# Attention with probabilities of six key tiles per head split into two fp16 parts for V's product, maxima from key and key difference, and an fp32 shift

**Profile.** The page is one execution under the profiler, slowest core; times in us unless marked ns, Lnnn a source line. Parts: engine busy times, 40 slices in busy tenths (PEclk is TensorE's granted clock), DMA queues, the critical chain, the costliest instruction groups (busy, mean ns, idle before and its releaser), DMA issues. The chain is left out here.

```text
span 1541.0 us, 23953 instructions
## 1 busy us (share of the span) xinstructions
PE 1460.8 (95%) x8765; PEld 656.0 (43%) x8765; DVE 1205.0 (78%) x2209; ACT 1048.9 (68%) x1202; POOL 568.3 (37%) x338
## 2 busy tenths in 40 slices
PE   5889999999999999999999999999999669899997
PEld 3333334333434333433433333433345346556655
DVE  5777888888888888888888888888888778855464
ACT  4766777777777777777777777777767455465564
POOL 4932433426060606243341606061000015455654
PEclk9999999999999999999999999999999869999999
DMA  1000010000000100001110000010303000000000
GB/s 38 1 8 7 8 8 8 11 8 8 8 8 8 11 8 8 8 8 8 9 10 8 8 8 8 8 11 8 62 10 108 1 1 1 2 8 1 6 7 7
DMA packets 25334, 18.08 MB, mean 12 GB/s; under 512 B 12680, under 2 KB 21136, under 8 KB 25232
## 3 DMA queue, kind: packets, MB, share of 16 engines
q1 hardware_dynamic: 25232, 16.76, 7.9%
HBM read 15.64 MB, written 1.11 MB: 11 GB/s over the span
## 5 line engine op out<-in xcount | busy, mean ns | idle before, releaser
L636 DVE TENSOR_TENSOR probs<-score_pv_ps,shift 128x512 f32<-128x512 f32 x1024 | 666.2, 686 | 199.7 <-PE score_pv_ps L501 196.2
L598 ACT ACTIVATE probs<-probs,cb 128x1024 f32<-128x1024 f32 x512 | 587.5, 1147 | 196.7 <-DVE probs L636 193.4
L499 PE MATMUL score_pv_ps<-q_hi,kc_hi 128*128 128x512 f16 x1024 | 390.6, 381 | 6.6 <-ACT shift L569 4.2
L500 PE MATMUL score_pv_ps<-q_lo,kc_hi 128*128 128x512 f16 x1024 | 389.1, 380 | 0.0
L501 PE MATMUL score_pv_ps<-q_hi,kc_lo 128*128 128x512 f16 x1024 | 389.1, 380 | 0.0
L564 ACT ACTIVATE dif_abs<-max_ps 128x1024 f32<-128x1024 f32 x248 | 251.6, 1014 | 120.9 <-PE max_ps L457 119.3
L623 DVE CUSTOM_DVE_ANT_0 dif_abs<-max_ps,dif_abs 128x1024 f32<-128x1024 f32 x248 | 301.2, 1215 | 0.8 <-ACT dif_abs L564 0.8
L513 PE MATMUL score_pv_ps<-probs,vpad 128*32 128x512 f32 x2048 | 247.9, 602 | 2.0 <-ACT probs L598 2.0
L442 POOL COPY cb<-cb_all 128x2 f32<-128x2 f32 x15 | 2.8, 185 | 626.7 <-ACT probs L598 626.6
L499 PEld LDWEIGHTS score_pv_ps<-q_hi,kc_hi 128*128 128x128 f16 x1024 | 99.8, 97 | 233.5 <-DVE probs L636 140.1
L756 POOL TENSOR_TENSOR a_lo<-a,a_hi 128x512 f16<-128x512 f32 x128 | 147.9, 1161 | 124.7 <-ACT a_hi L819 117.6
(11 more groups left out here) (194 smaller groups left out, 1435.0 us busy)
## 6 DMA issues: line engine op xcount, KB each, us to landing
shift<-shift_rows SPq DMA_DIRECT2D x60, 128.0 KB, 4.2
kc_scratch<-L_ffn_W_down SPq DMA_DIRECT2D x2, 1024.0 KB, 5.3
x<-L_attn_query SPq DMA_DIRECT2D x4, 256.0 KB, 4.1
out<-x SPq DMA_DIRECT2D x4, 256.0 KB, 2.4
shift_rows<-negmax SPq DMA_DIRECT2D x60, 1.0 KB, 3.0
taps_all<-L_attn_conv_w SPq DMA_DIRECT2D x8, 3.0 KB, 2.2
w_raw<-L_attn_Wq SPq DMA_DIRECT2D x1, 64.0 KB
w_raw<-L_attn_Wk SPq DMA_DIRECT2D x1, 64.0 KB
```

The costliest lines, as they stand in the source:

```text
L499: nc.tensor.matmul(dst, kc_hi[:, par, ks], q_hi[:, qs], start=True, stop=False)
L500: nc.tensor.matmul(dst, kc_hi[:, par, ks], q_lo[:, qs], start=False, stop=False)
L598: nc.scalar.activation(two, two, ACT.Exp, bias=cb[:, par, 0:1], scale=1.0 / SQD).then_inc(exp_done, 1)
L636: nc.vector.tensor_tensor(probs[:, (h * NT + kt) % PRING, c, :], score_bank(h, s), shift[:, par, c, :], ALU.add).then_inc(sub_done, 1)
```

**Timings so far.**

| what | value |
|---|---|
| time, median of 3 runs (lowest to highest) | 1543.65 us (1542.67 to 1543.81) |
| the profiled execution's own time, and its span | 1542.89 us, 1541.0 us |
| busy share of the span: TensorE, VectorE, ScalarE, GpSimd | 95%, 78%, 68%, 37% |
| addition of the shift, VectorE (line 636) | 1024 of 686 ns |
| maximum, VectorE (line 623) | 248 of 1215 ns |
| exponential, ScalarE (line 598) | 512 of 1147 ns |
| V's product, TensorE (line 513) | 2048 records of 602 ns, four column groups at a time |
| shift rows from DRAM to all partitions | 60 transfers of 128 KB, 4.2 us from issue to landing |

**Computes.**

```python
B, S, E, H, KS = (1, 2048, 128, 16, 3)
DH = E // H
scores = einsum('bhqd,bhkd->bhqk', Q, K) / sqrt(DH)
x = scores.transpose(0, 2, 1, 3).reshape(B * S, H, S)
x = conv_general_dilated(x, conv_w, window_strides=(1,), padding=[(1, 1)])   # over keys, mixes heads
scores = (x + conv_b[None, :, None]).reshape(B, S, H, S).transpose(0, 2, 1, 3)
weights = softmax(scores, axis=-1)
out = einsum('bhqk,bhkd->bqhd', weights, V)
```

**Modification.** In heads 1 to 14 the probabilities of key tiles 0, 2, 4, 6, 8 and 12 (in head 0 those of 6, 8 and 12, in head 15 none) are written by GpSimd as a high fp16 part and an fp16 remainder, into a ring of four slots that lies in the expert weights' space. V's columns in an fp16 high part and a remainder stand side by side in one 32-column tile, so the split tile's product is two fp16 matmuls per query chunk; the others stay fp32. The products' order is a list. The maxima come from products with the second half's difference to the first, ReLU of it, and the first half's high key part, so the sum of pairs falls away and the high keys have three buffers, the head after next being prepared. Shift and its rows are fp32. The addition of the two result halves moves from a copy on VectorE to GpSimd.

```diff
-PV_STEP = 2
-PVS = NT // PV_STEP
+PVS = NT // 2
+SPLIT, SPLIT_FIRST, HI_BY_ACT = (0, 2, 4, 6, 8, 12), (6, 8, 12), ()
+SPLIT_RING = 4
+PSCALE, VSCALE = 2.0 ** 7, 2.0 ** 5
...
-MAX_CATCH_UP = (5, 9, 13)
 MAX_AT = {(h, kt * NC): (h + 1) * NT + kt + MAX_LEAD for h in range(1, H - 1) for kt in range(NT) if h < H - 2 or kt < NT - MAX_LEAD}
-MAX_AT |= {(0, s): NT + i for i, s in enumerate(sorted([kt * NC for kt in range(1, NT)] + [kt * NC + 2 for kt in MAX_CATCH_UP]))}
+MAX_AT |= {(0, NC + i * 31 // 10): NT + i for i in range(NT + MAX_LEAD)}
...
+def splits(h):
+
+    return SPLIT_FIRST if h == 0 else SPLIT if h < H - 1 else ()
+
+
+def splits_through(h, kt):
+
+    return sum(len(splits(g)) for g in range(h)) + sum(k <= kt for k in splits(h))
+
+
+def hi_by_act_through(h, kt):
+
+    return sum(k in HI_BY_ACT for g in range(h) for k in splits(g)) + sum(k <= kt and k in HI_BY_ACT for k in splits(h))
+
+
+def v_products(h):
+
+    lag = {kt: min((kt + 5) // 2, PVS) if kt in splits(h) else (kt + 2) // 2 for kt in range(NT)}
+    return [sorted((kt for kt in range(NT) if lag[kt] == n), reverse=True) for n in range(1, PVS + 1)]
+
+
+def v_products_with(h, kt):
+
+    return h * PVS + next(n for n, kts in enumerate(v_products(h)) if kt in kts) + 1
...
+                kc_hi=sb("kc_hi", [P, 3, S], F16), kc_lo=sb("kc_lo", [P, 2, S], F16),
+                vpad=sb("vpad", [P, 2, NT, VW]), vsplit=sb("vsplit", [P, 2, NT // 2, VW], F16),
 
                 kc_scratch=sb("kc_scratch", [P, 2 * S]),
-                pair_sum=sb("pair_sum", [P, 2, S // 2], F16), pair_dif=sb("pair_dif", [P, 2, S // 2], F16),
+                pair_dif=sb("pair_dif", [P, 2, S // 2], F16),
...
-                shift_rows = nc.dram_tensor("shift_rows", (H, S), BF16, kind="Internal").ap()
+                shift_rows = nc.dram_tensor("shift_rows", (H, S), F32, kind="Internal").ap()
...
-            nc.vector.tensor_tensor(pair_sum[:, 0, :], acc[:, 0:S // 2], acc[:, S // 2:S], ALU.add)
-            nc.vector.tensor_tensor(pair_dif[:, 0, :], acc[:, 0:S // 2], acc[:, S // 2:S], ALU.subtract)
+            nc.vector.tensor_copy(kc_hi[:, 0, :], acc[:, :])
+            nc.vector.tensor_tensor(pair_dif[:, 0, :], acc[:, S // 2:S], acc[:, 0:S // 2], ALU.subtract)
...
+    probs_hi, probs_lo = ([keep[w + part][:, :, :].rearrange("p (i a) b -> p i (a b)", i=2)[:, i, :] for w in ("wdT_", "wuT_") for i in range(2)]
+                          for part in ("hi", "lo"))
...
+    def reuse_of_split(engine, h, kt):
+
+        n = splits_through(h, kt) - 1 - SPLIT_RING
+        before = [(g, k) for g in range(h + 1) for k in splits(g)]
+        if n >= 0:
+            engine.wait_ge(pv_done, v_products_with(*before[n]))
...
+            nc.gpsimd.tensor_tensor(q_lo[:, :], tap, q_hi[:, :], ALU.subtract).then_inc(first_ready, 1)
...
+            def high_keys(g):
+
+                if g >= 3:
+                    pool.wait_ge(score_done, (g - 2) * TILES)
+                step(nc.gpsimd.tensor_scalar(kc_hi[:, g % 3, :], acc, 1.0, 0.0, ALU.mult, ALU.add), g, "khi")
+
+            def pair_keys(g):
+
+                if g >= 2:
+                    pool.wait_ge(max_done, (g - 1) * 2 * NT)
+                step(nc.gpsimd.tensor_tensor(pair_dif[:, g % 2, :], acc[:, S // 2:S], acc[:, 0:S // 2], ALU.subtract), g, "dif")
+
+            def low_keys(g):
+
+                if g >= 2:
+                    pool.wait_ge(score_done, (g - 1) * TILES)
+                step(nc.gpsimd.tensor_tensor(kc_lo[:, g % 2, :], acc, kc_hi[:, g % 3, :], ALU.subtract), g, "klo")
+
+            def values(g, done, sem):
+
+                cols = slice(g * DH, (g + 1) * DH)
+                hi, lo = (vsplit[:, g % 2, :, a:a + DH] for a in (0, VW // 2))
+                even = V[:, 0:NT:2, cols]
+                nc.gpsimd.tensor_copy(vpad[:, g % 2, :, 0:DH], V[:, :, cols]).then_inc(sem, 1)
+                nc.gpsimd.tensor_copy(hi, even).then_inc(sem, 1)
+                pool.wait_ge(sem, done + 2)
+                nc.gpsimd.tensor_tensor(lo, even, hi, ALU.subtract).then_inc(sem, 1)
+                pool.wait_ge(sem, done + 3)
+
+            def next_values(g):
+
+                if g >= 2:
+                    pool.wait_ge(pv_done, (g - 1) * PVS)
+                values(g, pool_count(g, "klo"), pool_step)
+
+            def split(h, kt):
+
+                if kt not in splits(h):
+                    return
+                n = splits_through(h, kt) - 1
+                src = probs[:, (h * NT + kt) % PRING, :, :].rearrange("p c q -> p (c q)")
+                if kt in HI_BY_ACT:
+                    pool.wait_ge(act_hi_ready, hi_by_act_through(h, kt))
+                else:
+                    pool.wait_ge(exp_done, h * EXPS + (kt + 1) * NC // 2)
+                    reuse_of_split(pool, h, kt)
+                    nc.gpsimd.tensor_scalar(probs_hi[n % SPLIT_RING], src, 1.0, 0.0, ALU.mult, ALU.add).then_inc(pool_hi_ready, 1)
+                    pool.wait_ge(pool_hi_ready, n + 1 - hi_by_act_through(h, kt))
+                nc.gpsimd.tensor_tensor(probs_lo[n % SPLIT_RING], src, probs_hi[n % SPLIT_RING], ALU.subtract).then_inc(split_ready, 1)
+
+            def result(h):
+
+                pool.wait_ge(pv_copied, h + 1)
+                oT_tiles = oT[:, :].rearrange("p (t r) -> p t r", r=VW)
+                nc.gpsimd.tensor_tensor(U[:, :, h, :], oT_tiles[:, :, 0:VR], oT_tiles[:, :, VW // 2:VW // 2 + VR], ALU.add).then_inc(U_ready, 1)
...
+            first_head_keys()
+            first_values()
+            for h in range(H):
+                low, new = h + 1 < H, h + 2 < H
+                if low:
+                    low_keys(h + 1)
+                    next_values(h + 1)
+                split(h, 0)
+                if new:
+                    tap_product(h + 2, 0)
+                split(h, 2)
+                if h:
+                    result(h - 1)
+                if new:
+                    tap_product(h + 2, 1)
+                split(h, 4)
+                if new:
+                    tap_sum(h + 2, 1)
+                split(h, 6)
+                if new:
+                    tap_product(h + 2, 2)
+                split(h, 8)
+                if new:
+                    tap_sum(h + 2, 2)
+                split(h, 10)
+                if new:
+                    high_keys(h + 2)
+                    pair_keys(h + 2)
+                split(h, 12)
+                split(h, 14)
+            result(H - 1)
...
-                max_products(G, 0, pair_sum, max_banks(G))
+                max_products(G, 0, kc_hi[:, G // NT % 3, :], max_banks(G))
...
-                    mm = nc.tensor.matmul(dst[:, j * P:(j + 1) * P], negmax[:, c * TPC + j, None].broadcast_to([P, P]), identb[:, :],
+                    mm = nc.tensor.matmul(dst.rearrange("k (p j) -> k j p", j=TPC)[:, j, :], negmax[:, c * TPC + j, None].broadcast_to([P, P]), ident[:, :],
...
-                nc.tensor.matmul(dst, kc_hi[:, par, ks], q_hi[:, qs], start=True, stop=False)
-                nc.tensor.matmul(dst, kc_hi[:, par, ks], q_lo[:, qs], start=False, stop=False)
+                nc.tensor.matmul(dst, kc_hi[:, h % 3, ks], q_hi[:, qs], start=True, stop=False)
+                nc.tensor.matmul(dst, kc_hi[:, h % 3, ks], q_lo[:, qs], start=False, stop=False)
...
+                kts = v_products(h)[m]
+                if m == 0 and h:
+                    pe.wait_ge(pool_step, pool_count(h, "values_lo"))
                     pe.wait_ge(pv_copied, h)
                 elif m == 0:
-                    pe.wait_ge(first_values_ready, 2)
-                for kt in range(m * PV_STEP, (m + 1) * PV_STEP):
-                    for c in range(NC):
-                        mm = nc.tensor.matmul(pv_ps[c * VW:(c + 1) * VW, :], vpad[:, par, kt, :], probs[:, (h * NT + kt) % PRING, c, :],
-                                              start=(kt == 0), stop=(kt == NT - 1), tile_position=(0, c * VW))
+                    pe.wait_ge(first_values_ready, 4)
+                for kt in kts:
+                    first, last = m == 0 and kt == kts[0], m == PVS - 1 and kt == kts[-1]
+                    if kt in splits(h):
+                        n = splits_through(h, kt) - 1
+                        pe.wait_ge(split_ready, n + 1)
+                        for part, is_lo in ((probs_hi[n % SPLIT_RING], False), (probs_lo[n % SPLIT_RING], True)):
+                            for c in range(NC):
+                                mm = nc.tensor.matmul(pv_ps[c * VW:(c + 1) * VW, :], vsplit[:, par, kt // 2, :], part[:, c * BANK:(c + 1) * BANK],
+                                                      start=first and not is_lo, stop=last and is_lo, tile_position=(0, c * VW))
+                    else:
+                        pe.wait_ge(exp_done, h * EXPS + (kt + 1) * NC // 2)
+                        for c in range(NC):
+                            mm = nc.tensor.matmul(pv_ps[c * VW:(c + 1) * VW, :], vpad[:, par, kt, :], probs[:, (h * NT + kt) % PRING, c, :],
```

(114 more changed lines are left out.)

27 lines of the change are left out of this document (8 added, 19 removed).

**Predicted.** The prediction took TensorE to set the pace in the heads, busy for 599.6 of 600 us. Its sum was 1543.65 - 37 (split tiles) + 4 (slack and transfers) + 2 (start) = 1512.5 us, predicted as 1512, range 1500 to 1532.

**Outcome.** The edit saved 3.7% of the run time.

| | before | after |
|---|---|---|
| time, median | 1543.22 us | 1486.22 us (1485.24 to 1486.90) |
| ratio, 95% interval | | 0.963 (0.9613 to 0.9647) |
| span of the profiled execution | 1541.0 us | 1484.2 us |
| first shift addition | 62.6 us | 56.0 us |
| head 0, head 1 | 81.6, 73.7 us | 75.1, 69.4 us |

A head's length is the distance between its first shift addition and the next head's. The 57 us come from the start (6.6 us), head 0 (6.5), head 1 (4.3), heads 2 to 14 (13 x 2.96 = 38.5) and the last head (1.3), with 0.3 us lost behind the heads. The start, heads 0 and 1 and the last head together hold 18.7 us, a third of the gain.

The account below looks back on a forecast made before the run.

Parts of the forecast that it names:

- TensorE's passes: V's products in the heads: two fp16 parts save 0.43 us a split tile, 87 tiles, 37 us.
- GpSimd: Each head: two passes per split tile bring its work to some 61 us of 68.7, with few waits.
- The start: Ahead of the first maxima: four-pass transposes of the shift and another key copy cost 2 us more.
- Heads 0 and 1: First two heads: three split tiles in the first, six in the next, 0.43 us saved each; no separate term.
- The waits: Each head: less slack behind three score banks and shift rows doubled to 256 KB add 0.25 us, 4 us in all.
- a small item: GpSimd in each head: values and the result together add about 2 us.

**Why the prediction was wrong, though its main term was right.**

The prediction was 1512 us in a range of 1500 to 1532; the measured time is 1486.22 us. The direction was right. The main cause of the gain is that V's product with a split key tile takes two fp16 passes of TensorE in place of four fp32 ones. With the split alone taken out of the changed kernel the time is 1521.76 us, so the split gives 35.5 of the 57 us. The gain was about 26 us larger than forecast, and the terms that were wrong lie outside the split: about 9 us in the start, 7 us in heads 0 and 1, 8 us in the waits of heads 2 to 14, and under 2 us in the last head.

**TensorE's passes, right.** The prediction had 0.43 us a tile and 37 us in all. With each fp16 product of a split tile done twice, four passes again, the kernel took 1523.19 us: 37.0 us back for 87 tiles, 0.43 us each. A head with six such tiles went from 68.38 to 70.96 us.

**GpSimd, right.** The prediction put its work at 61 us of a head of 68.7 and counted on few waits. In the changed kernel it is busy for 531 of 600 us, still waits 4.8 us in each head for the scores to end, and no matmul of TensorE waits for it in heads 2 to 13.

**The start, wrong in sign.** The step that failed first was the term of 2 us more for the fp32 transposes of the shift and for another key copy. In the profile the first shift addition came 6.6 us earlier (56.0 against 62.6 us), although the changed kernel's first key products happened to run partly at the lower clock there (5.3 us for eight, where the changed kernel without the split, whose start is the same, had 3.7 us and its first shift addition at 54.2 us). The prediction priced the new work and did not look at what the old order cost:

- Q's remainder was made by GpSimd in the first stage, beside VectorE's key steps. They take turns there: GpSimd's four quarter passes took 10.6 us where one whole pass takes 4.09 us, VectorE's pair steps 2.1 us in place of 1.22. The pass moved behind the stage, alone, made the kernel before 7.7 us faster (1535.54 us). The Trainium skill's page "SBUF — State Buffer", section "Who interferes with whom", says that a VectorE instruction with two SBUF inputs and a GpSimd instruction that reads SBUF contend, and that the lock on the port pair they share is exclusive. The trace agrees: the VectorE key step that began during the first quarter pass took 3.13 us, where the step ahead of it took 2.35 us.
- The bf16 shift was copied with strides, 1.4 us each time for four times, and TensorE waited 4.2 us for it. The fp32 form alone made the kernel before 6.6 us faster (1536.55 us), although its sixteen transposing products take 3.8 us in place of 1.2 us: the first score product follows the last of the first maxima after 3.0 us in place of 5.0 us. Only a part of the 6.6 us lies in the start; heads 0 and 1 have 4.1 us of it and the last V product 1.7 us.
- Each of these idle stretches, 6.2 and 4.2 us, was followed by TensorE at its lower level, 1.2 GHz: score products 0.43 us apart in place of 0.215, some 2.5 us lost behind the second stretch alone. In the changed kernel the granted clock is 1.00, 2.4 GHz, from the first maxima to the end of the heads.

**Heads 0 and 1, wrong.** The prediction took them as heads like the others, with three split tiles in head 0, a gain of 1.3 us there. Head 0 gained 6.5 us and head 1 4.3 us. Three doubled maxima had made TensorE wait in head 0; spread evenly, alone, they made the kernel before 3.2 us faster (1539.67 us). Head 1 had waited 2.5 us for its shift rows, and with the fp32 shift alone it was 2.3 us shorter.

**The waits, wrong in sign.** The prediction added 0.25 us a head, 4 us, for less slack behind the score banks and for transfers of double size. The doubled transfers were quicker (the broadcast 3.6 us to landing in place of 4.2, the write of rows 1.4 in place of 3.0). A steady head lost waits: 71.34 us before, 70.93 us with all of the change but the split, 68.38 us with it. The 0.4 us, 5 to 6 us in all, are not in any of the runs with the spread maxima, the later Q remainder or the fp32 shift alone, where a head stays at 71.33 to 71.34 us. In the trace before they are TensorE's waits for a maximum and for a shift addition some 3 us after the head's transposition. There VectorE copied the result for 0.31 us, and its next additions began 0.97 us after the transposition; with all of the change but the split, the copy gone, they began 0.63 us after it, and these waits are gone too. The traces point at the copy, but no run moved it alone, so that it is the cause is not shown; the new maxima products and the loss of a 0.19 us bias copy on GpSimd came with it.

The four parts tried one by one sum to 35.5 + 7.7 + 6.6 + 3.2 = 53.0 us, and with 0.4 us in each of 13 heads to 58 us, against 57.0 measured. The later Q remainder and the fp32 shift hold the same 1.7 us of the very last V product, which took 3.62 us at TensorE's lower clock before and 1.92 us in both; counted once, the sum is 56.5 us. No edit works on that product, and what sets the moment of the lower clock there is open: this part of the gain is luck.

**What the prediction didn't see at all.** It took the addition of the result's halves on GpSimd for a small item. With this addition on VectorE the changed kernel took 1560.26 us, 74 us more, and 1.0115 of the kernel before (1.0098 to 1.0132). It has two SBUF inputs and was held for a whole GpSimd pass of 4.1 us in 14 of the 16 heads; the two with no pass beside it took 0.31 us. TensorE then waited 3.3 us in each of these heads and ran on at its lower clock. With GpSimd busy for nine tenths of a head, this placement decided whether the change pays.

**What to carry to other kernels.**

When an engine is at its limit, count the passes of its work and price the saving by rows of the same form: here this term came out within 2 us of 37. Then give the one-off stretches the same look, not only the steady state: read the idle time ahead of the first unit, and what runs beside each step there, as the rest of the gain hid in waits that new code happened to remove. Before GpSimd is filled with passes over SBUF, look for VectorE instructions with two SBUF inputs, however small, and move them away, as one of 0.3 us cost about 5 us a head here.

**What the runs showed of the hardware.**

- A VectorE addition of 128x144 fp32 with both inputs in SBUF took 4.08 us beside a GpSimd subtraction of 4.07 us that had begun 0.16 us earlier, and so it went in 14 of 16 heads; with no GpSimd pass beside it, it took 0.31 us. VectorE's shift additions, with one input in PSUM, stayed at 686 ns while GpSimd's share of the span rose from 37% to 71%.
- With VectorE held for 3.8 us longer in each head, TensorE waited 3.3 us and then, behind 13 of the 14 holds, had a granted clock of 0.50 for at least 3.4 us, against 1.00 throughout without the hold. A head lost about 5 us.
- Rows written to DRAM in fp32, 16 bytes per partition, landed in 1.4 us; in bf16, 8 bytes per partition, they took 3.0 us.
- A ScalarE copy of 128x512 from PSUM took 0.59 us when contiguous in fp32 and 1.41 us when strided into bf16. Which of the two differences counts was not tried.
- Four fp16 matmuls of 128x32 weights in four column groups advance together: the next four start 0.21 us later, as after one matmul of full width.
